# Query rows stored and loaded on GpSimd's DMA queue instead of SyncE's

## The edit

GpSimd issues the four query stores and the sixteen query loads of a tile, after its own two operations for the tile's inputs. SyncE keeps the key stores and loads, and the waits at the end of its iteration for both. Semaphores, buffers and sizes are as before.

```diff
                 if there(k):
 
-                    for done, count, rows_dram, width, src, stored in (
-                            (pd, k * PD + 8, key_rows, W1, KT[:], k_stored),
-                            (pa, k * PA + 4, query_rows, N, QT[:].rearrange("p (h w) -> p h w", w=N), q_stored)):
-                        sp.wait_ge(done, count)
-                        for b in range(B):
-                            dst = rows_dram.rearrange("s t (b h) w -> b t h s w", b=B)[b]
-                            for h in range(2):
-                                sp.dma_start(dst[:, h], src[b * STEPS:(b + 1) * STEPS, 4 * h:4 * h + 4, :]).then_inc(stored, 16)
+                    sp.wait_ge(pd, k * PD + 8)
+                    for b in range(B):
+                        dst = key_rows.rearrange("s t (b h) w -> b t h s w", b=B)[b]
+                        for h in range(2):
+                            sp.dma_start(dst[:, h], KT[b * STEPS:(b + 1) * STEPS, 4 * h:4 * h + 4, :]).then_inc(k_stored, 16)
+                    sp.wait_ge(k_stored, 64 * (k + 1))
                     for r in range(NGRP):
                         if there(k - 1):
 
                             sp.wait_ge(pq_done, (k - 1) * STEPS + GRP * (r + 1))
-                        for rows_dram, dst, arrived, stored in ((key_rows, KB, kb_in[r], k_stored),
-                                                                (query_rows, QB, qb_in[r], q_stored)):
-                            if r == 0:
-                                sp.wait_ge(stored, 64 * (k + 1))
-                            for s in range(4):
-                                steps = slice(GRP * r, GRP * r + GRP)
-                                sp.dma_start(dst[N * s:N * s + N, steps, :, :].rearrange("p t g w -> p (t g w)"),
-                                             rows_dram[s, steps].rearrange("t g w -> (t g w)").partition_broadcast(N)).then_inc(arrived, 16)
+                        for s in range(4):
+                            steps = slice(GRP * r, GRP * r + GRP)
+                            sp.dma_start(KB[N * s:N * s + N, steps, :, :].rearrange("p t g w -> p (t g w)"),
+                                         key_rows[s, steps].rearrange("t g w -> (t g w)").partition_broadcast(N)).then_inc(kb_in[r], 16)
 
                     for r in range(NGRP):
                         sp.wait_ge(kb_in[r], 64 * (k + 1))
@@ GpSimd's iteration
                     cell_inputs(k)
                 if k == 0:
                     route(1)
+                if there(k):
+                    query_transfers(k)
+
+            def query_transfers(k):
+                pool.wait_ge(pa, k * PA + 4)
+                for b in range(B):
+                    dst = query_rows.rearrange("s t (b h) w -> b t h s w", b=B)[b]
+                    for h in range(2):
+                        pool.dma_start(dst[:, h], QT[b * STEPS:(b + 1) * STEPS, :].rearrange("p (h w) -> p h w", w=N)[:, 4 * h:4 * h + 4, :]).then_inc(q_stored, 16)
+                pool.wait_ge(q_stored, 64 * (k + 1))
+                for r in range(NGRP):
+                    if there(k - 1):
+                        pool.wait_ge(pq_done, (k - 1) * STEPS + GRP * (r + 1))
+                    for s in range(4):
+                        steps = slice(GRP * r, GRP * r + GRP)
+                        pool.dma_start(QB[N * s:N * s + N, steps, :, :].rearrange("p t g w -> p (t g w)"),
+                                       query_rows[s, steps].rearrange("t g w -> (t g w)").partition_broadcast(N)).then_inc(qb_in[r], 16)
```

## What the kernel has to compute

```python
x = x + 0.5 * ffn(layernorm(x))
x = x + cell(layernorm(x))
x = x + 0.5 * ffn(layernorm(x))

def step(S, inp):                       # the cell, for each batch and head; S is 32 x 32
    k, v, q, beta = inp
    kn = k / (jnp.linalg.norm(k, axis=-1, keepdims=True) + 1e-06)
    retrieved = jnp.einsum('bhij,bhj->bhi', S, kn)
    delta = v - retrieved
    S = jnp.tanh(beta[..., None] * S + delta[..., None] * kn[..., None, :])
    Sq = jnp.einsum('bhij,bhj->bhi', S, q)
    out = Sq * jax.nn.silu(Sq)
    return (S, out)
```

## Baseline

| | before |
|---|---|
| median of 3 runs | 1672.7 us (1671.31 to 1674.85) |
| profiled execution, its own time | 1671.85 us |
| span of the profile | 1670.0 us |
| VectorE (DVE) busy | 1572.3 us, 94% |
| ScalarE (ACT) busy | 1509.2 us, 90% |
| TensorE (PE) busy | 1172.2 us, 70% |
| GpSimd (POOL) busy | 48.8 us, 3% |
| KB<-key_rows | 256 transfers of 264.0 KB, 14.0 us from issue to landing |
| QB<-query_rows | 256 transfers of 256.0 KB, 17.2 us |
| key_rows<-KT | 64 transfers of 33.0 KB, 2.3 us |
| query_rows<-QT | 64 transfers of 32.0 KB, 2.0 us |

### One profiled run, no edit

How to read it: one execution, slowest core, us unless ns; L and a number is a source line. 1 busy time by engine, 2 the same in 40 slices (tenths; PEclk the granted TensorE clock), 3 DMA queues, 4 the chain that set the end, 5 groups by cost and what they waited for, 6 DMA issues and landing times.

```text
span 1670.0 us, 39322 instructions
## 1 busy us (share of the span) xinstructions
PE 1172.2 (70%) x7100; PEld 966.7 (58%) x7100; DVE 1572.3 (94%) x14494; ACT 1509.2 (90%) x7119; POOL 48.8 (3%) x59
## 2 busy tenths in 40 slices
PE   6477667776667777667777766777766777766686
PEld 6366556655556565555655555665555656555576
DVE  4599999999999999999999999999999999999993
ACT  3599999999999999999999999999999999999992
POOL 0000000000000000000000000000000000000000
PEclk9686699999999999999999999999999999997797
DMA  5724517081450907236090632708154180815500
GB/s 126 155 58 97 118 44 171 5 175 39 98 118 20 197 5 153 60 82 135 9 208 5 134 79 61 156 5 187 27 116 101 39 178 3 175 38 109 108 2 4
DMA packets 78827, 150.27 MB, mean 90 GB/s; under 512 B 53040, under 2 KB 62192, under 8 KB 62192
## 3 DMA queue, kind: packets, MB, share of 16 engines
q1 hardware_dynamic: 78576, 147.77, 41.6%
HBM read 142.41 MB, written 5.31 MB: 88 GB/s over the span
## 4 chain that ended last, share of the span: by engine, by line
DVE 69%; issue 12%; ACT 11%; PE 4%; DMA 2%; SPq 1%; POOL 0%; POOLq 0%; DVEq 0%; ACTq 0%
DVE PR L804 19%; DVE UU L816 12%; DVE WT L810 11%; DVE PQ L824 10%; DVE HG L752 7%; DVE DEL L804 4%; ACT SR L569 3%; ACT QS L562 3%; ACT qs_ps L562 2%; DMA QB<-query_rows 2%; ACT HS L504 1%; PE acc_ps L399 1%; DVE xn L651 1%; PE up L383 1%; PE up L384 1%
## 5 line engine op out<-in xcount | busy, mean ns | idle before, releaser
L399 PE MATMUL acc_ps<-WD,HG 128*128 128x128 f32 x2048 | 384.5, 304 | 414.0 <-DVE HG L752 413.3
L804 DVE CUSTOM_DVE_ANT_0 PR<-SR,KB 128x33 f32<-128x33 f32 x4096 | 620.2, 189 | 19.8 <-ACT KB L552 15.4
L399 PEld LDWEIGHTS acc_ps<-WD,HG 128*128 128x128 f32 x2048 | 284.2, 195 | 540.6 <-DVE HG L752 538.4
L562 ACT ACTIVATE qs_ps<-SR,BN 128x32 f32<-128x32 f32 x2048 | 576.9, 282 | 10.6
L569 ACT ACTIVATE SR<-UU 128x64 f32<-128x64 f32 x2048 | 516.4, 252 | 71.9 <-DVE UU L816 46.1
L562 ACT ACTIVATE QS<-SR,BN 128x32 f32<-128x32 f32 x2048 | 533.3, 309 | 0.0
L810 DVE TENSOR_TENSOR WT<-KB,DEL 128x64 f32<-128x64 f32 x2048 | 444.7, 217 | 9.0 <-issue 0.9
L824 DVE TENSOR_TENSOR PQ<-SR,QB 128x128 f32<-128x128 f32 x1024 | 383.9, 375 | 4.1 <-DMA QB<-query_rows 3.6
L804 DVE DVE_READ_ACCUMULATOR2_ANT DEL<- 128x1 f32 x4096 | 339.8, 83 | 0.4
L383 PE MATMUL up<-XT,WU 128*128 128x256 f32 (+1 forms) x1152 | 321.8, 363 | 3.3 <-ACT CT L499 2.6
L384 PE MATMUL up<-CT,SEL 128*128 128x256 f32 (+1 forms) x1152 | 319.5, 361 | 0.0
(11 more groups left out here) (95 smaller groups left out, 537.1 us busy)
## 6 DMA issues: line engine op xcount, KB each, us to landing
KB<-key_rows SPq DMA_DIRECT2D x256, 264.0 KB, 14.0
QB<-query_rows SPq DMA_DIRECT2D x256, 256.0 KB, 17.2
key_rows<-KT SPq DMA_DIRECT2D x64, 33.0 KB, 2.3
WU<-in_w_up SPq DMA_DIRECT2D x4, 512.0 KB, 6.7
WD<-in_w_down SPq DMA_DIRECT2D x4, 512.0 KB, 7.2
query_rows<-QT SPq DMA_DIRECT2D x64, 32.0 KB, 2.0
XA<-in_x SPq DMA_DIRECT2D x32, 32.0 KB, 2.1
out_y<-OT SPq DMA_DIRECT2D x32, 32.0 KB, 1.9
```

What stands on the lines that cost most here:

```text
L399: ins = pe.matmul(acc[u], HG[:, e % BUFS, u, :], WD[:, e, :], start=False, stop=(e == EC - 1 and u == us[-1]))
L562: ins = act.activation(QS[h][:, hh, :], SR[:, (t - 1) % RING, g, 0:N], ACT.Identity, scale=beta[:, hh, h, t:t + 1])
L804: ins = dve.tensor_tensor_reduce(PR[:, g, :], SR[:, (t - 1) % RING, g, :], KB[:, t, g, :], 1.0, 0.0, ALU.mult, ALU.add, DEL[:, g:g + 1])
```

## A guess before measuring

It took VectorE to bound the kernel where the change acts. 1672.7 us plus 13 us for 15 turns, less 1 us at the start and some 3 us from two queues, gave about 1682 us, range 1668 to 1715.

## Timing with the edit

New time over old: 1.0792, so slower.

| | before | after |
|---|---|---|
| median | 1672.4 us (4 runs) | 1805.7 us (4 runs) |
| ratio | | 1.0792, 95% interval 1.0779 to 1.0806 |
| span of the profile | 1670.0 us | 1803.2 us |
| VectorE busy | 1572.3 us, 94% | 1570.5 us, 87% |
| ScalarE busy | 1509.2 us, 90% | 1509.5 us, 84% |

A forecast was written before the change was run, and what follows sets the result against it.

The forecast's parts named there:

- the side: Whole kernel: slower by over 0.2% at chance 0.48, within 0.2% at 0.36, faster by over 0.2% at 0.16.
- the link that pays: ScalarE's copy into KB: sharing lands key group 0 up to 5 us later, 2 to 3 us past its use.
- the slack: Between key group 0 landing at about 744 to 746 and ScalarE's copy into KB at 746.6: about 0 to 2 us.
- the start of the two queues: Group 0 loads at each turn: GpSimd's probably start within a microsecond or two of SyncE's, the DMA engines already full.
- 0.7 us sooner: SyncE's first key load: waiting only for the key stores, it can start about 0.7 us sooner.
- how much stands ahead: Turns between tiles: key group 0, 1,056 KB or 5.0 us at 213 GB/s, shares with query loads, landing up to 5 us later.
- the 0.9 us a turn: Each of the 15 turns between tiles: about 0.9 us lost to sharing, 13 us in all.
- halves: DMA engines at group 0: if both queues get half, the key group lands up to 5 us later.
- The terms won: Gains set against the turns' cost: 1 us at the start and some 3 us where two queues move more than one.
- The 1 us of the first tile: First tile: 1 us won, counted after the first key load's earlier start.
- The 3 us from two queues moving more than one: Transfers on both queues: some 3 us regained where two queues move more than one.
- The rival that was priced: GpSimd builds each of its 20 transfers so slowly that query rows come 4 us late every turn: 60 us; no separate chance.

## Review

### Why the prediction was wrong

**The main cause.** The twelve query loads of groups 0 to 2, 3.15 MB, were issued on GpSimd's queue 5.5 us ahead of SyncE's first key load (at the turn looked at closely), and 2.38 MB of them still ran between that issue and the landing of the first key group, which ScalarE needs at each turn between tiles. ScalarE's wait for key rows rose from 7.5 to 139.8 us, 132.3 of the 133 us. Holding the query loads until the key stores had landed brought the time from 1805.7 to 1686.8 us, with both queues in use; holding back only groups 1 to 3 until key group 0 had landed brought it to 1687.6 us.

**Right: the side, and the link that pays.** The prediction said that the keys' first group, needed by ScalarE's copy into KB, would land late through sharing, and that nothing the queries wait for could win much. That is where the time went. The chance of slower was put at 0.48, and the forecast was 1682 us, with 1715 us as the top of the range; 1805.7 us lies far outside it.

**Right: the slack.** It allowed 0 to 2 us between the landing of the first key group and its use. In the kernel before the group landed at 745.3 us and was copied at 746.6, and over the 15 turns the slack was 1.6 us on average, 0.5 to 2.4.

**Wrong: the start of the two queues.** It had GpSimd's loads begin "within a microsecond or two of SyncE's". In twelve of the fifteen turns they began 4.5 to 6.7 us ahead, 5.5 at the one looked at. The queries were ready early (GpSimd's stores start 2.2 us ahead of the key stores), GpSimd's four stores took 2.54 us to issue and landed 1.6 us later, and the key stores then landed behind query packets: the key load came 7.4 us after the first key store, where it had been 5.35 us. The forecast had it 0.7 us sooner. The price per turn was worked out for a tie. In the one turn of the changed kernel with a tie (0.5 us) the wait was 0.3 us.

**Wrong: how much stands ahead.** This is the step that mis-sized the sum: 0.9 us a turn was forecast and 8.8 us came (132.3 / 15). It weighed group 0 of the queries against group 0 of the keys, 1.05 MB, "up to 5 us". But nothing held groups 1 and 2 of the queries either: the tile before has done 53 of its 64 steps when the rows are ready, and those groups ask for 32 and 48. On one queue the key loads stood between them; on a queue of its own GpSimd issued all twelve in 5.85 us. The prediction said that nothing holds back the key groups 1 and 2, and didn't ask the same of the queries. With the head start kept but only group 0 in it the wait was 0.9 us a turn; with all three groups, 8.8 us.

**Not derived: the 0.9 us a turn.** Up to 5 us of delay less 0 to 2 us of slack is 3 to 5 us past the use, where the prediction wrote 2 to 3, and the 0.9 us of its sum follows from neither. By its own figures fifteen turns could cost 45 to 75 us, beyond the top of its range. When the query loads waited for the key stores, so that both queues started together in every turn, the wait was 0.9 us in twelve turns and nothing in three. That this is near the forecast's 0.9 is luck: key group 0 landed 10.6 us after its first load there and 7.6 us before (means of 15 turns), 3.0 us later and not 5, its load started 0.8 us sooner, and the slack of 1.6 us took most of what was left.

**Wrong: halves.** It let the two queues share from the issue on. At the turn looked at, after the first key load was issued, the queue with the head start had the engines to itself for 5.2 us (1.16 MB against none), of which 1.1 us also pass when nothing stands ahead; the two shared only then (1.22 and 1.50 MB in the next 12.9 us). With the keys on GpSimd's queue and the queries on SyncE's it was the same the other way round. The Trainium skill's page "DMA: Bandwidth & Descriptors", section "Queues, rings and completion order", says that each DMA engine takes turns between its queues, a packet at a time. The trace agrees with it for the later stretch and not for those first 5.2 us; what the engines already held at that moment no run here shows.

**The terms won.** The 1 us of the first tile did not come: VectorE waited 8.5 us for the values and 3.7 us for the queries there, 8.6 and 2.1 before. The 3 us from two queues moving more than one did not come either. From 2 to 20 us after the first key load the changed kernel moved 215 GB/s on average, and the kernel before 220. The section "Issuing engines are not separate DMA queues" of the same page of the Trainium skill says that issuing from several engines saves issue time alone, since all end on the same 16 DMA engines. The changed kernel agrees with it. The run in which both queues started together does not quite: it moved 236 GB/s, 7% more than one queue, and its first key group still took 3.0 us longer from issue to landing than before.

**The rival that was priced, and the one that was not.** A GpSimd that issues slowly, with late query rows, was priced at 60 us and did not happen: it took 0.49 us for a load, SyncE 0.42. The opposite, a GpSimd that issues promptly and all at once, was the outcome and had no price.

When both queues start together 14 us remain (11.7 us between the spans of the profiles); in the profile ScalarE's waits for key rows are 12.8 us longer than before, 0.9 us in each of twelve turns and 1.6 us in the first tile. Whether all query loads held until the first key group has landed would cost less was not tried.

### What to carry to other kernels

A queue that several kinds of transfers share is also their order of priority; before splitting it, list for each turn which loads are released at once and in which microsecond each queue would begin, and divide the bytes that stand ahead of the urgent one by the measured rate. Here the urgent load was 1.08 MB, and 2.38 MB came between. If two queues are wanted, the one with the less urgent data needs a wait on an event of the urgent one: holding the query loads until the key stores had landed was worth 119 us.

### What the runs showed of the hardware

- Two DMA queues with large loads did not divide the engines from the moment of issue. The one issued 5.5 us ahead ran alone for a further 5.2 us, and with the keys on GpSimd's queue and the queries on SyncE's, issued 7.2 us ahead, SyncE's ran alone for a further 6.2 us. A key load's first packets need about 1.1 us from issue when nothing stands ahead (737.11 to 738.2 in the kernel before).
- Started within 1 us of each other, the two queues moved 236 GB/s together in loads to 32 partitions each, where one queue alone moved 220. With the one 5.5 us ahead it was 215.
- Small stores landed late behind another queue's large loads. The load that waits for the four key stores was issued 4.8 us after the end of their own issue (792.82 - 787.99), when GpSimd's loads had begun at 787.32, and 2.2 us after it (1335.50 - 1333.33) at the turn where they had not begun.
- GpSimd's queue wrote the same query stores in fewer packets. The line of DMA packets of the two pages, before and then after:

```profile
DMA packets 78827, 150.27 MB, mean 90 GB/s; under 512 B 53040, under 2 KB 62192, under 8 KB 62192
```

```profile
DMA packets 63467, 150.27 MB, mean 83 GB/s; under 512 B 36656, under 2 KB 45808, under 8 KB 46832
```

Packets under 512 B fell by 16,384, and 1,024 of 2 KB or more came for them: 64 stores of 32 KB are 2.1 MB, so 128 B each before and 2 KB each after. Issue and landing hardly changed by it (0.62 and 0.63 us a store, 2.0 and 1.9 us to landing).
